# Score matmuls in calls of four heads behind the last turning of a group, in a hybrid attention kernel

## The chip, the cores and the metric

The kernel runs on the 8 cores of one Trainium2 chip. A core has five engines that run beside each other and meet at semaphores: TensorE (matmuls and turnings, called PE in the profile; PEld is its weight loads), VectorE (DVE), ScalarE (ACT), GpSimd (POOL) and SyncE (SP), which here only issues DMAs. The metric is the device time of the slowest core in microseconds, as the median of several runs.

## The reference

Two images of 128 channels and 64x64 tokens go through a hybrid layer. What the change touches is the neighbourhood attention of layer 0, cut to its core:

```python
B, DIM, H, W = (2, 128, 64, 64)
DH, HEADS, K = (32, 4, 7)
# each token looks at a 7x7 window (clipped at the borders)
Kw = kt[:, :, ih, iw, :]
Vw = vt[:, :, ih, iw, :]
attn = jnp.einsum('bnhwd,bnhwijd->bnhwij', q, Kw)
attn = attn + rpb[:, bih, biw][None]
attn = jax.nn.softmax(attn.reshape(Bb, HEADS, Hh, Ww, k * k), -1)
out = jnp.einsum('bnhwij,bnhwijd->bnhwd', attn, Vw)
```

A projection, layer norms and linear layers with residuals follow, then a causal linear attention and a mixture of eight experts, two chosen per token. Everything is float32.

## The kernel before

Four cores share an image. Each does layer 0 for the whole image, and the second half of the work for its own two of eight bands; the cores exchange nothing. So one core's work can be read by itself.

The image is cut into `NBLK` = 8 bands of 8 rows (512 tokens). The attention stage, lines 905 to 1140, takes some 56 to 166 us and walks through `PAIRS` = 64 steps `g`, eight to a band `m`, called s0 to s7 here. A step is one head of half a band: four strips of 8 columns, each with two blocks `t` of 4 rows. Four steps (the four heads, `g % 4`) make a group, and a band has two. Per step:

- TensorE multiplies queries with keys into the PSUM bank `SP[h]` of its head (`scores`, line 1073: matmuls with 32 rows and 32 columns, whose `tile_position` names head and strip).
- VectorE adds the table of biases and takes minima, two operations per step (`score`, line 956), into `S`, a ring of `DEEP` = 5 steps.
- ScalarE takes two exponentials with their sums (`exps`, line 1020).
- VectorE takes the reciprocal (`recip`, line 965), GpSimd multiplies with it into `FR` (line 912).
- TensorE turns the step's probabilities into one of two banks `PP` (`turn`, line 1087), ScalarE copies them to `PT`, and for every fourth step (s3 and s7) VectorE does (`store_pt`, line 945).
- Once per group TensorE multiplies with the values into `OP` (`weigh`, line 1102).

Into the same queues go, once a band: projection (`project`, lines 178 and 184) and second projection (`project_w1`) of the band before, their statistics on VectorE, the first residual (line 213), and the queries of the band after next (`queries`, line 327), which VectorE stores to `Q` (`store_q`, line 333). They share the bank `QP`. The queries wait for the first residual.

The order of each engine is written out by hand, as a loop over `g` with leads and lags. In iteration `g`, VectorE does `recip(g+2)` and `score(g+4)`, ScalarE `exps(g+3)` and the copy of step `g-1`, TensorE the turning of `g`; before it, at even `g`, TensorE issues the scores of steps `g+6` and `g+7`, two heads. Such a score call is 16 matmuls, which the trace shows as 32 records. The copy of step `g-1` on VectorE stands behind `score(g+4)`; turning `g+1` waits for it, since there are only two banks `PP`. Within a band TensorE's order is: scores, turnings s0 and s1, weighing; scores, turnings s2 and s3, projection; scores, turnings s4 and s5, weighing, second projection; scores, turnings s6 and s7, queries.

Of the kernel before, what the change touches and what calls it, by code (L numbers as in the profile page):

```python
# [17 lines left out]
HEADS, DH, K = 4, 32, 7  # L18
# [17 lines left out]
STRIPS = W // QC  # L36
PAIRS = NBLK * STRIPS
# [6 lines left out]
HALF = STRIPS // 2  # L44
PTS = 2 * HEADS

LEAD = dict(scores=6, score=4, exps=3, recip=2)
LAG = dict(pt=1, weigh=2)
VG = BLK // P
SLICES = YH * PW // CHK  # L50
# [12 lines left out]
def wait(eng, sem, value):  # L63

    if value > 0:
        eng.wait_ge(sem, value)

def build(nc, x, xt, kept, prep, rows, rpb, laT, expw, rw, rb, expb, own, out):
    ctx = ExitStack()  # L70
    with ctx:
# [252 lines left out]
        def queries(pe, bank, m):  # L324

            r0 = m * BROWS + PADT
            nc.tensor.matmul(bank[:], WQ[:], Y[:, r0:r0 + BROWS, R:R + W].rearrange("p r (s c) -> p s r c", c=QC),
                             start=True, stop=True).then_inc(q_made, 1)
# [17 lines left out]
        def keys(pe, bank, m):  # L346
            nc.tensor.matmul(bank[:], WK[:], Y[:, m * BROWS + PADT:(m + 1) * BROWS + PADT, R:R + W],
                             start=True, stop=True).then_inc(k_made, 1)
# [485 lines left out]
        with ExitStack() as mem:  # L834
# [59 lines left out]
            def strips_of(g):  # L894

                return range(HALF * (g // HEADS % 2), HALF * (g // HEADS % 2 + 1))
# [51 lines left out]
            @block.vector  # L948
            def _(dve):
                def score(g):  # L950
                    if g < PAIRS:
                        m, h = g // STRIPS, g % HEADS
                        wait(dve, s_made, g + 1)
                        wait(dve, exp_done, 2 * (g - DEEP + 1))
                        for t in range(2):
                            nc.vector.tensor_tensor_reduce(  # L956
                                S[:, g % DEEP, t, :], SP[h][:, t * NK:(t + 1) * NK],
                                tab[:, g // HEADS % 2, row_class(m, t), h, :], 1.0, 3.0e38,
                                ALU.add, ALU.min, smin[:, g % DEEP, t:t + 1]).then_inc(scored, 1)

                def recip(g):
                    if g < PAIRS:
                        wait(dve, exp_done, 2 * (g + 1))
                        wait(dve, normed, g - DEEP + 1)
                        nc.vector.reciprocal(erec[:, g % DEEP, :], esum[:, g % DEEP, :]).then_inc(rec_done, 1)  # L965

                for g in range(LEAD["score"]):
                    score(g)
                    if g == 1:
                        store_q(dve, QP, 1)  # L970
                    if g < LEAD["recip"]:
                        recip(g)
                earlier_out(dve)
                for g in range(PAIRS):
                    m, s = pair(g)
                    recip(g + LEAD["recip"])
                    score(g + LEAD["score"])
                    if s == 0 and 1 <= m < NBLK - 1:
                        wait(dve, s_made, STRIPS * m)
                        store_q(dve, QP, m + 1)  # L980
                    if not on_act(g - LAG["pt"]):
                        store_pt(dve, g - LAG["pt"])

                    if m >= 2 and s == BEFORE[m][0]:
                        sample(dve, 3, m - 2, rT[:, m - 2], "x1_ready")
                    if 1 <= m <= IN_NA and s == 4:
                        sample(dve, 2, m - 1, QP, "p_made")
                    if 1 <= m <= IN_NA and s == 5:
                        gather(dve, 2, m - 1)
                    if m == NBLK - 1:  # L990
                        if s == 4:
                            stats(dve, 4, 0, QP, "u_turned")
                        if s == 5:
                            stats(dve, 2, m - 1, PROJECTED, "p_made")
                        if s == 6:
                            layer_end(dve, QP, 0)
                        if s == 7:
                            stats(dve, 5, 0, xT[:, 0], "t0_ready")
                    if m >= 2 and s == BEFORE[m][1]:
                        gather(dve, 3, m - 2)  # L1000
                    if 1 <= m <= IN_NA and s == 6:
                        first_residual(dve, QP, m - 1)
                    if m >= 3 and s == 1:
                        offset(dve, 3, m - 3)
                    if m == NBLK - 1 and s == BEFORE[m][3]:
                        offset(dve, 3, m - 2)
                for g in range(PAIRS, PAIRS + LAG["pt"]):
                    if not on_act(g - LAG["pt"]):
                        store_pt(dve, g - LAG["pt"])
                first_residual(dve, PROJECTED_W1, NBLK - 2)  # L1010
# [46 lines left out]
            def _(pe):  # L1057
                mm = nc.tensor.matmul

                def scores(g):  # L1060

                    if g < PAIRS:
                        m = g // STRIPS
                        wait(pe, q_ready, m + 1)
                        if m >= NBLK - 2:
                            pe.wait_ge(k_stored, NBLK)
                        wait(pe, scored, 2 * (g + 1 - HEADS + 1))
                        for t in range(2):
                            r0 = BROWS * m + QR * t
                            for j, s in enumerate(strips_of(g)):  # L1070
                                for h in (g % HEADS, g % HEADS + 1):
                                    hs = slice(h * DH, (h + 1) * DH)
                                    ins = mm(SP[h][j * NQ:(j + 1) * NQ, t * NK:(t + 1) * NK], Q[hs, m % 2, 2 * s + t, :],  # L1073
                                             KEY[hs, r0:r0 + KR, s * QC:s * QC + KC], start=True, stop=True,
                                             tile_position=(h * DH, j * NQ))
                                    if t == 1 and j == HALF - 1:
                                        ins.then_inc(s_made, 1)

                def turn(g):
                    wait(pe, normed, g + 1)  # L1080
# [23 lines left out]
                                         tile_position=(0, h * DH))  # L1104
                    ins.then_inc(pv_done, 1)

                for g in range(0, LEAD["scores"], 2):
                    if g == HEADS:

                        queries(pe, QP, 1)  # L1110
                    scores(g)
                pe.wait_ge(q_ready, 2)
                keys(pe, QP, NBLK - 1)
                for g in range(PAIRS):
                    m, s = pair(g)
                    if g % 2 == 0:
                        scores(g + LEAD["scores"])
                    turn(g)
                    if m == 0 and s in LATE_V:

                        pe.wait_ge(k_stored, NBLK)
                        pe.wait_ge(v_stored, LATE_V[s])
                        values(pe, QP, LATE_V[s])
# [740 lines left out]
```

## Time and profile before

| | us |
|---|---|
| median of 3 runs | 273.84 (273.23 to 274.53) |
| the profiled execution | 274.83 |
| its span, slowest core (core 7) | 273.0 |
| spans of the 8 cores | 269.4 to 273.0 |
| TensorE busy in it | 228.5 (84%) |
| VectorE busy | 192.8 (71%) |
| ScalarE busy | 174.7 (64%) |
| GpSimd busy | 152.8 (56%) |

The profile is that of the slowest core. Busy time of an engine is the time in which it has an instruction under way; matmuls overlap, so for TensorE the distance from the start of one block of matmuls to the start of the next says more than the length of either. In a listing in order of time, a bracket gives the idle time ahead of a row and the instruction that ended it.

### The profile page before, as it was taken

What the parts mean: (1) busy time and instruction counts of PE and PEld (TensorE: products, weight loads), DVE (VectorE), ACT (ScalarE), POOL (GpSimd) and SP (SyncE); (2) the same over time, 40 slices, a digit from 0 to 9 for tenths busy, and PEclk for the clock granted to TensorE, in tenths of its full rate; (3) what the DMA queues carried; (4) which work ended last, traced back from release to release, by engine and by line L of the source; (5) the groups of instructions that cost most, each with busy time, mean ns of one, the idle gap of its engine ahead of it and who ended that gap; (6) DMA issues with size and microseconds to landing.
All of it is one profiled execution on the core that took longest, in us unless ns stands there. A gap on an engine that the chain in (4) does not pass through costs nothing. (4 is left out here: it accounts for less than half of the span.)

```text
span 273.0 us, 9118 instructions; the slowest of 8 cores (269.4 to 273.0 us)
## 1 busy us (share of the span) xinstructions
PE 228.5 (84%) x3186; PEld 168.7 (62%) x3186; DVE 192.8 (71%) x1010; ACT 174.7 (64%) x523; POOL 152.8 (56%) x208
## 2 busy tenths in 40 slices
PE   0266598978999999899998888949998887999994
PEld 0264385726686868586867675829887764854341
DVE  0779988245677878878888675885878734766984
ACT  1021288949997978778799945846886555253643
POOL 4264794039667888878797862584544530021453
PEclk9999999999999999999999999997999997999988
DMA  6994135442333322410000000000000000000002
GB/s 141 286 326 140 45 129 174 134 123 74 107 104 87 86 81 76 151 31 4 2 6 4 4 2 0 2 1 1 2 0 4 0 0 0 2 1 0 1 0 78
DMA packets 18867, 16.44 MB, mean 60 GB/s; under 512 B 2869, under 2 KB 17158, under 8 KB 18822
## 3 DMA queue, kind: packets, MB, share of 16 engines
q1 hardware_dynamic: 18688, 15.86, 19.9%
q8 instruction: 25, 0.41, 0.6%
q14 instruction: 20, 0.16, 0.2%
q10 hardware_dynamic: 134, 0.02, 0.1%
HBM read 11.66 MB, written 4.20 MB: 58 GB/s over the span
## 5 line engine op out<-in xcount | busy, mean ns | idle before, releaser
L1020 ACT ACTIVATE E<-S,smin 128x140 f32<-128x140 f32 x128 | 51.1, 404 | 4.4 <-DVE smin L956 3.7
L912 POOL TENSOR_TENSOR FR<-E,erec 128x280 f32<-128x280 f32 x64 | 41.5, 654 | 17.6 <-DVE erec L965 17.1
L169 POOL TENSOR_TENSOR rs<-ve,halfneg 128x4 f32<-128x4 f32 x32 | 33.0, 1030 | 29.9 <-DVE ve L161 29.7
L1087 PE MATMUL PP<-keep,FR 128*112 128x128 f32 (+2 forms) x256 | 36.2, 278 | 3.9 <-DVE PT L945 2.2
L956 DVE CUSTOM_DVE_ANT_0 S<-SP,tab 128x140 f32<-128x140 f32 x128 | 33.0, 295 | 8.1 <-PE SP L1073 7.6
L945 ACT ACTIVATE PT<-PP 112x512 f32<-112x512 f32 x48 | 28.3, 590 | 14.8 <-PE PP L1087 14.8
L1087 PEld LDWEIGHTS PP<-keep,FR 128*112 128x112 f32 (+2 forms) x256 | 26.7, 127 | 12.8 <-issue 6.8
L1073 PE MATMUL SP<-KEY,Q 32*32 32x140 f32 x1024 | 23.4, 288 | 2.5 <-PEq L377 1.2
L1020 ACT ACTIVATION_READ_ACCUMULATOR E<-S,smin 128x1 f32 x128 | 24.5, 192 | 0.0
L1073 PEld LDWEIGHTS SP<-KEY,Q 32*32 32x32 f32 x1024 | 14.0, 103 | 13.1 <-issue 10.8
L965 DVE RECIPROCAL erec<-esum 128x2 f32<-128x2 f32 x64 | 10.2, 160 | 13.0 <-ACT E L1020 12.3
L1102 PE MATMUL OP<-PT,V 112*32 112x64 f32 x1024 | 17.6, 220 | 1.3 <-issue 1.3
L1102 PEld LDWEIGHTS OP<-PT,V 112*32 112x32 f32 x1024 | 15.1, 110 | 4.2 <-issue 4.0
L554 POOL TENSOR_TENSOR trs<-tve,halfneg 128x4 f32<-128x4 f32 x8 | 8.4, 1048 | 10.8 <-DVE tve L722 10.8
L1471 POOL TENSOR_TENSOR half<-prod 128x256 f32<-128x256 f32 x8 | 5.8, 730 | 15.0 <-ACT prod L1509 15.0
L1465 POOL TENSOR_TENSOR rs<-ve,halfneg 128x4 f32<-128x4 f32 x2 | 2.0, 1008 | 21.1 <-DVE ve L1585 21.1
L237 ACT ACTIVATE att<-rT,nb,rs 128x128 f32<-128x128 f32 x32 | 13.7, 484 | 0.0
L358 PEld LDWEIGHTS VP<-WV,Y 128*112 128x112 f32 x72 | 9.7, 191 | 4.1 <-issue 4.0
L158 DVE BATCH_NORM_AGGREGATE mvs<-bn 128x2 f32<-128x6 f32 x128 | 11.8, 153 | 0.2 <-issue 0.2
L279 DVE SCALAR_TENSOR_TENSOR xT<-Z,rs,xT 128x128 f32<-128x128 f32 x28 | 7.9, 344 | 5.2 <-PE Z L184 3.4
L631 DVE BATCH_NORM_STATS2 stat<-att 128x6 f32<-128x512 f32 x8 | 5.1, 685 | 8.7 <-DMA att<-in_x 8.7
L945 DVE COPY PT<-PP 112x512 f32<-112x512 f32 x16 | 10.9, 684 | 0.4 <-PE PP L1087 0.4
(321 smaller groups left out, 602.6 us busy)
## 6 DMA issues: line engine op xcount, KB each, us to landing
V<-values SPq DMA_DIRECT2D x72, 56.0 KB
att<-in_x SPq DMA_DIRECT2D x4, 512.0 KB, 8.9
xT<-in_xt SPq DMA_DIRECT2D x4, 512.0 KB, 13.3
values<-vtok SPq DMA_DIRECT2D x9, 224.0 KB, 3.0
tab<-bias_table SPq DMA_DIRECT2D x8, 210.0 KB
bias_table<-far SPq DMA_DIRECT2D x3, 210.0 KB
EW<-in_expw SPq DMA_DIRECT2D x1, 512.0 KB
out<-oT SPq DMA_DIRECT2D x4, 128.0 KB, 1.8
```

The costliest lines, as they stand in the source:

```text
L158: inc(nc.vector.bn_aggr(mvs[k][:, d, t, :], bn[k][:, d, t, :]), f"mv{k}")
L169: inc(nc.gpsimd.tensor_tensor(rs[k][:, m, :], ve[k][:, m % 2, :], halfneg[:], ALU.pow), f"rs{k}")
L237: inc(nc.scalar.activation(xn[:, m % 2, tile(t)], rT[:, m, tile(t)], ACT.Identity, bias=nb[3][:, m, t:t + 1], scale=rs[3][:, m, t:t + 1]), ...
L358: ins = nc.tensor.matmul(bank[0:CHK, tile(n)], Yflat[:, j * CHK:(j + 1) * CHK], WV[:], start=True, stop=True)
L912: nc.gpsimd.tensor_tensor(frames[:, g % DEEP], E[:, g % DEEP], erec[:, g % DEEP, :].unsqueeze(2).broadcast_to([P, 2, NK]), ALU.mult).then_ ...
L945: ins = nc.scalar.activation(dst, src, ACT.Copy) if on_act(g) else nc.vector.tensor_copy(dst, src)
L956: nc.vector.tensor_tensor_reduce(S[:, g % DEEP, t, :], SP[h][:, t * NK:(t + 1) * NK], tab[:, g // HEADS % 2, row_class(m, t), h, :], 1.0, ...
L965: nc.vector.reciprocal(erec[:, g % DEEP, :], esum[:, g % DEEP, :]).then_inc(rec_done, 1)
L1020: nc.scalar.activation(E[:, g % DEEP, t, :], S[:, g % DEEP, t, :], ACT.Exp, bias=smin[:, g % DEEP, t:t + 1], scale=-1.0, accum_out=esum[:, ...
L1073: ins = mm(SP[h][j * NQ:(j + 1) * NQ, t * NK:(t + 1) * NK], Q[hs, m % 2, 2 * s + t, :], KEY[hs, r0:r0 + KR, s * QC:s * QC + KC], start=Tru ...
L1087: ins = nc.tensor.transpose(PP[g % 2][0:keys_in, at:at + P], FR[:, g % DEEP, begin:begin + keys_in], ident)
L1102: ins = mm(OP[hs, 2 * NQ * s:2 * NQ * (s + 1)], V[:, m + c, s, hs], PT[:, (HEADS * n + h) % PTS, c, :, j * NQ:(j + 1) * NQ], start=c == 0, ...
```

## The change

`scores` no longer takes a step and does two heads, but takes a group `n` and does all four heads: 32 matmuls in one call, into the four banks `SP`. In the innermost loop the heads now run over 0 to 3 for each strip. The semaphore `s_made` counts groups, not steps; it is raised once per call. The call waits until VectorE has read all steps of the group before.

TensorE issues `scores(n+2)` behind the turning of the last step of group `n`, where before two-head calls stood ahead of every second turning. At the start, group 0 is issued, then the queries of band 1, the last band's keys, and group 1.

VectorE does `score(g+4)` and `score(g+5)` at every even step and none at odd ones; at the start it reads four steps and takes the first two reciprocals behind them.

```diff
-LEAD = dict(scores=6, score=4, exps=3, recip=2)
+LEAD = dict(score=4, exps=3, recip=2)
...
-                        wait(dve, s_made, g + 1)
+                        wait(dve, s_made, g // HEADS + 1)
...
-                for g in range(LEAD["score"]):
+                for g in range(HEADS):
                     score(g)
                     if g == 1:
                         store_q(dve, QP, 1)
-                    if g < LEAD["recip"]:
-                        recip(g)
+                for g in range(LEAD["recip"]):
+                    recip(g)
...
                     recip(g + LEAD["recip"])
-                    score(g + LEAD["score"])
+                    if g % 2 == 0:
+                        score(g + LEAD["score"])
+                        score(g + LEAD["score"] + 1)
                     if s == 0 and 1 <= m < NBLK - 1:
-                        wait(dve, s_made, STRIPS * m)
+                        wait(dve, s_made, 2 * m)
...
-                def scores(g):
-
-                    if g < PAIRS:
-                        m = g // STRIPS
+                def scores(n):
+
+                    if n < PAIRS // HEADS:
+                        m = n // 2
...
-                        wait(pe, scored, 2 * (g + 1 - HEADS + 1))
+                        wait(pe, scored, 2 * HEADS * n)
                         for t in range(2):
                             r0 = BROWS * m + QR * t
-                            for j, s in enumerate(strips_of(g)):
-                                for h in (g % HEADS, g % HEADS + 1):
+                            for j, s in enumerate(strips_of(HEADS * n)):
+                                for h in range(HEADS):
...
-                                    if t == 1 and j == HALF - 1:
-                                        ins.then_inc(s_made, 1)
+                        ins.then_inc(s_made, 1)
...
-                for g in range(0, LEAD["scores"], 2):
-                    if g == HEADS:
-
-                        queries(pe, QP, 1)
-                    scores(g)
+                scores(0)
+                queries(pe, QP, 1)
                 pe.wait_ge(q_ready, 2)
                 keys(pe, QP, NBLK - 1)
+                scores(1)
                 for g in range(PAIRS):
                     m, s = pair(g)
-                    if g % 2 == 0:
-                        scores(g + LEAD["scores"])
                     turn(g)
+                    if g % HEADS == 3:
+                        scores(g // HEADS + 2)
```

The places in the order on which the prediction rests are two. The first is TensorE in a middle band, from the turnings of s6 and s7 to those of s0 and s1 of the next band. `x15` and `x31` stand for further matmuls of the same call. Before:

```order
L1073 MATMUL SP<-KEY,Q 32x140 [waits scored,q_ready]
L1073 MATMUL SP<-KEY,Q 32x140 x15
L1087 MATMUL PP<-keep,FR 112x128 [waits pt_ready0,normed]
...
L1087 MATMUL PP<-keep,FR 112x128 [waits pt_ready1,normed]
...
L327 MATMUL QP<-Y,WQ 128x512 [waits x1_ready,q_ready]
L1073 MATMUL SP<-KEY,Q 32x140 [waits scored,q_ready]
L1073 MATMUL SP<-KEY,Q 32x140 x15
L1087 MATMUL PP<-keep,FR 112x128 [waits pt_ready0,normed]
...
L1087 MATMUL PP<-keep,FR 112x128 [waits pt_ready1,normed]
```

The same stretch of TensorE now:

```order
L1088 MATMUL PP<-keep,FR 112x128 [waits pt_ready0,normed]
...
L1088 MATMUL PP<-keep,FR 112x128 [waits pt_ready1,normed]
...
L1075 MATMUL SP<-KEY,Q 32x140 [waits scored,q_ready]
L1075 MATMUL SP<-KEY,Q 32x140 x31
L327 MATMUL QP<-Y,WQ 128x512 [waits x1_ready,q_ready]
L1088 MATMUL PP<-keep,FR 112x128 [waits pt_ready0,normed]
...
L1088 MATMUL PP<-keep,FR 112x128 [waits pt_ready1,normed]
```

Two calls, one ahead of the turnings and one behind the queries, have become one call of twice the matmuls between the turnings and the queries. In the other half of the band it stands in the same way between turning s3 and the projection.

The second place is VectorE in a middle band, iterations s4 and s5 (`BN_STATS` of `bn2` are the statistics of the projection, the rows on `bn3` are left out). Before:

```order
L965 RECIPROCAL erec<-esum 128x2 [waits normed,exp_done]
L956 ISA S,smin<-SP0,tab 128x140 [waits exp_done,s_made]
...
L945 COPY PT<-PP1 112x512 [waits pv_done,p_turned]
L150 BN_STATS bn2<-QP 128x6 [waits mv2,p_made]
...
L965 RECIPROCAL erec<-esum 128x2 [waits normed,exp_done]
L956 ISA S,smin<-SP1,tab 128x140 [waits exp_done,s_made]
...
L158 BN_AGGR mvs2<-bn2 128x2 [waits stats2,ve2]
```

And now:

```order
L965 RECIPROCAL erec<-esum 128x2 [waits normed,exp_done]
L956 ISA S,smin<-SP0,tab 128x140 [waits exp_done,s_made]
...
L956 ISA S,smin<-SP1,tab 128x140 [waits exp_done,s_made]
...
L945 COPY PT<-PP1 112x512 [waits pv_done,p_turned]
L150 BN_STATS bn2<-QP 128x6 [waits mv2,p_made]
...
L965 RECIPROCAL erec<-esum 128x2 [waits normed,exp_done]
L158 BN_AGGR mvs2<-bn2 128x2 [waits stats2,ve2]
```

The reads of a second step (`SP1`) have come ahead of the copy of PT for s3.

## Rows read from the trace of the kernel before

**Rows 1.** The page's first part: busy us (share of span), instructions.

```profile
PE 228.5 (84%) x3186; PEld 168.7 (62%) x3186; DVE 192.8 (71%) x1010; ACT 174.7 (64%) x523; POOL 152.8 (56%) x208
```

**Rows 2.** Busy time by stretch, one band: length, engines' busy us, granted clock, DMA.

```profile
98.72:111.33 12.61, 12.24 (x309) 9.38 (x308) 10.44 (x66) 10.19 (x41) 10.72 (x14) 1.00 0.27 76
```

**Rows 3.** TensorE in order of time, one band: start, length, instruction, [idle before].

```profile
100.40 0.62 PE L1087 MATMUL PP<-keep,FR 128*112 128x128 f32 x4 [0.37 <-DVE PT L945]
100.95 1.10 PE L1102 MATMUL OP<-PT,V 112*32 112x64 f32 x64
101.98 0.72 PE L1073 MATMUL SP<-KEY,Q 32*32 32x140 f32 x32
102.63 1.09 PE L1087 MATMUL PP<-keep,FR 128*112 128x128 f32 x8
103.56 0.38 PE L178 MATMUL QP<-bias,ones 96*128 96x512 bf16 x1
...
105.41 1.09 PE L1087 MATMUL PP<-keep,FR 128*112 128x128 f32 x8
106.43 1.10 PE L1102 MATMUL OP<-PT,V 112*32 112x64 f32 x64
...
108.67 0.73 PE L1073 MATMUL SP<-KEY,Q 32*32 32x140 f32 x32
109.34 1.08 PE L1087 MATMUL PP<-keep,FR 128*112 128x128 f32 x8
110.26 1.15 PE L327 MATMUL QP<-Y,WQ 128*128 128x512 f32 x2
...
113.01 0.62 PE L1087 MATMUL PP<-keep,FR 128*112 128x128 f32 x4 [0.38 <-DVE PT L945]
```

**Rows 4.** VectorE in order of time, same band: two reads, store of Q, copy.

```profile
103.65 0.30 DVE L956 CUSTOM_DVE_ANT_0 S<-SP,tab 128x140 f32<-128x140 f32 x1
103.88 0.30 DVE L956 CUSTOM_DVE_ANT_0 S<-SP,tab 128x140 f32<-128x140 f32 x1
...
111.52 0.75 DVE L333 TENSOR_SCALAR Q<-QP,bq 128x512 f32<-128x512 f32 x1 [0.54 <-PE QP L327]
112.18 0.68 DVE L945 COPY PT<-PP 112x512 f32<-112x512 f32 x1
```

**Rows 5.** Score matmuls under way by stretch within one call; then a halted call.

```profile
101.97:102.04 0.07, 0.06 (x8) 1.00 0.41 124
102.04:102.12 0.08, 0.08 (x8) 1.00 0.49 147
102.12:102.19 0.07, 0.07 (x16) 1.00 0.44 125
...
114.59 0.70 PE L1073 MATMUL SP<-KEY,Q 32*32 32x140 f32 x25
115.73 0.44 PE L1073 MATMUL SP<-KEY,Q 32*32 32x140 f32 x7 [0.44 <-issue]
```

**Rows 6.** In order of time, the start of the stage: TensorE, VectorE's first read.

```profile
56.58 1.26 PE L1073 MATMUL SP<-KEY,Q 32*32 32x140 f32 x64 [1.19 <-PEq L377]
57.39 0.30 DVE L956 CUSTOM_DVE_ANT_0 S<-SP,tab 128x140 f32<-128x140 f32 x1 [7.59 <-PE SP L1073]
...
57.77 1.25 PE L327 MATMUL QP<-Y,WQ 128*128 128x512 f32 x2
```

**Rows 7.** In order of time, around turning s1 of bands 1, 6 and 7.

```profile
71.01 0.60 ACT L945 ACTIVATE PT<-PP 112x512 f32<-112x512 f32 x1
...
75.19 0.62 PE L1087 MATMUL PP<-keep,FR 128*112 128x128 f32 x4 [0.36 <-DVE PT L945]
...
139.09 0.62 PE L1087 MATMUL PP<-keep,FR 128*112 128x128 f32 x4 [0.37 <-DVE PT L945]
...
149.82 0.63 PE L228 MATMUL QP<-keep,att 128*128 128x128 f32 x4 [0.72 <-ACT att L237]
...
151.04 1.09 PE L1087 MATMUL PP<-keep,FR 128*112 128x128 f32 x8
```

## The prediction

> **What bounds the kernel now.** I read the page's first part, then busy time of one steady band of the attention stage, then TensorE and VectorE in order of time, then the start of the stage and its last band. TensorE has the most busy time [rows 1]. The change touches only the attention stage, about 56 to 166 us, eight bands of eight steps s0 to s7. In a steady band (12.61 us from turning s1 to turning s1) TensorE is busy 12.24 us at a granted clock of 1.00, the 2.4 GHz level; VectorE has 10.44, ScalarE 10.19, GpSimd 10.72 [rows 2]. TensorE's rows follow each other without holes but for one: turning s1 waits for VectorE's copy of PT [rows 3]. So the period is TensorE's queue plus that wait. But the others have only 1.9 to 2.4 us of slack in 12.6, so TensorE alone can't give more than that.
>
> Cut the band at the starts in [rows 3]. Turning s1 and weighing 1.58 (100.40 to 101.98), score call 0.65, turnings s2 and s3 0.93, projection and score call 1.85 (so 1.20 + 0.65), turnings s4 and s5 1.02, weighing and second projection 2.24, score call 0.67, turnings s6 and s7 0.92, and 2.75 from the queries (110.26) to the next turning s1 (113.01): 12.61. In the last piece stands the fourth score call of the band, yet it costs nothing there: queries, VectorE's store of Q 1.26 after their start, its copy of PT at 112.18 taking 0.68, turning s1 0.15 behind the copy's end [rows 4] run on beside it. So **three score calls of four are on the path, 1.97 us a band**. The naive count (all calls halved) is too large by the fourth.
>
> **Part 1: one call of four heads, T.** Before, a call is 32 records (two per matmul) and 0.65 us up to the next instruction. Within it eight start in the first 0.07 us, none in the next 0.08, eight more after that [rows 5]: a round of eight, then the array is awaited. Eight is two heads times four strip columns. With four heads sixteen tiles are there, and the idle 0.08 us of a round has room for the other eight starts. The number of rounds stays four, and only the last has eight more starts, some 0.06 us. Lower bound of T: 0.65, a two-head call. Upper bound: 1.19, the 64 records of two calls in a row at the stage's start (56.58 to 57.77) [rows 6]. I take **T = 0.72** (0.65 + 0.06, rounded up), near the lower end, since the gap within a round is seen in a row and the 1.19 holds two calls of eight tiles.
> The Trainium skill, "TensorE: Matmul & The Clock Gate", section on packing small matmuls, says that tiles of different rows and columns run at once, each adding about 4 ns, up to sixteen. By it T would be about 0.68 (an estimate from that page) and the gain half a microsecond more than below. The row shows the same kind of overlap for eight tiles, none here for sixteen.
>
> **Part 2: where the call stands.** It moves from ahead of a turning to behind turnings s3 and s7, four steps at once, and two steps later than before relative to VectorE's reading. VectorE now reads two steps at every even one. Take s4: VectorE's reads of the new scores wait for the call, and behind them on VectorE are queued the copy of PT for s3, then the statistics and all the rest; turning s5 needs that copy. Cost: first read 0.16 behind the call (57.39 minus 56.58 minus 0.65 [rows 6]); four reads at 0.23 (103.65 to 103.88 [rows 4]) are 0.92; copy 0.68; 0.15 to turning s5. That is T + 1.91 after the call's start. TensorE itself would be there after T + 1.20 (projection) + 0.46 (half of a pair of turnings), T + 1.66. So **a new wait of 0.25 us a band** at turning s5. At s0 the same chain ends T + 1.91 after the start of the call, and the queries' chain T + 2.75: hidden, with 0.84 to spare. The Trainium skill, "TensorEngine Tiling (Array Packing)", section "PSUM Bottleneck", warns of just this: tiling quickens TensorE, not the reading of PSUM. The rows bear it out for s5 alone.
>
> New period: 1.58 + 0.93 + T + 1.91 + 0.55 (turning s5) + 2.24 + 0.92 + T + 2.75 = 10.88 + 2T = 12.32, against 12.61. The fourth call is no longer hidden, as all that is left of the four is on the path. **Gain 0.29 a band**, and five such periods lie between turning s1 of band 1 (75.19) and of band 6 (139.09) [rows 7]: 1.45 us.
> I laid the other engines along this period: ScalarE's exponentials for s6 end some 0.3 us before VectorE needs them, the first residual ends some 0.4 us before the queries wait for it, GpSimd is early everywhere. The stall of some 0.8 us in band 4 between 25 and 7 records of a call is one of feeding and I let it stand.
>
> **Part 3: start and end of the stage.** At the start the second half of the group's scores comes sooner, but band 0 is set by ScalarE's queue, whose copy of PT for step 5 (71.01, 0.60 long [rows 7]) is there at the same time. It frees turning s7 at 71.61 + 0.15 = 71.76; with 0.46 and the call, now ahead of the queries, and 2.75, turning s1 of band 1 comes at 74.97 + T = 75.69 against 75.19. **Loss 0.50.** At the end, band 6 has no queries(m+2) and no store of Q. Before: turning s1 of band 6 at 139.09, turning s1 of band 7 at 151.04 + 0.46 = 151.50, in it a wait for ScalarE at 149.82 and a call on the path [rows 7]; 12.41. After: 1.58 + 0.93 + T + 1.91 + 0.55 + 2.24 + 0.92 + T + 1.91 = 10.04 + 2T = 11.48; the old wait lies beside the last call. **Gain 0.93.** Band 7 has no score calls in either kernel, and its TensorE order is the same, so that shift goes on to the stage's end and, as each later stage begins behind it, to the end.
>
> **Sum.** 5 x (1.73 - 2T) + (2.37 - 2T) - (T - 0.22) = 11.24 - 13T; with T = 0.72 it is 1.88 us. The profiled execution took 274.83 (span 273.0), 0.99 above the median of 273.84; against itself it becomes 272.95, against the median **272.0 us**. The sum changes sign at T = 0.865.
>
> **Rivals.**
> - *The array takes eight small matmuls at once, not sixteen* (slower). Place: every four-head call. T is then 1.1 to 1.19, that of two calls in a row; price 11.24 - 13 x 1.19 = -4.2, so 276.9 to 278.1. It decides from T = 0.865. For it: in [rows 6] 64 records over all four heads took 1.19, and no row shows more than eight at once. Against: there the heads came two and two, and eight is exactly the tiles that one call names.
> - *The call is fed too slowly.* In band 4 a call halted after 25 records [rows 5]; if about 25 stand ready and the others come at the mean pace of [rows 6] (1.19 / 64 = 0.019), then the last starts at 0.7 and T is 0.80 to 0.9: gain 0.84 to loss 0.5, some 273.5. Against: before each call now stand two turnings, eight records in 0.92 us, time to refill.
> - *VectorE is later than laid out.* It has 10.44 busy in 12.32 and now waits twice a band for TensorE. Should each of the eleven halves lose another 0.25 us in copies of PT or exponentials that come late, that is 2.75: slower by 0.9, 274.7.
> - *The new wait is not there* (copy and turning overlap better, T at its lower end): 11.24 - 8.6 + 6 x 0.25 = 4.2 faster, 269.6. All 16 calls' saving, 16 x (1.30 - 0.72) = 9.3, would need VectorE and GpSimd to run with almost no slack; 264.5, unlikely.
> - That the change doesn't do what it says: the orders show that it does.
>
> **How the numbers follow.** Forecast (T 0.66 to 0.78, path as laid out, 271 to 273) 0.52; eight at once 0.13; fed slowly 0.12; VectorE later 0.11; no new wait 0.10; all the saving 0.02. The range leaves out eight at once and all the saving: **269.6 to 275.4**. About 0.5%, 1.4 us, is what a measurement of this kernel can tell from no change; the forecast's case gives faster when T is below 0.76, most of it (0.42), and no difference in the rest; with the rivals faster 0.54, same 0.26, slower 0.20.
>
> **What would show it.** A score call in one block of 64 records, 0.72 to the next instruction (1.1 or more: the first rival). TensorE's turning s5 waiting some 0.25 for DVE PT; turning s1 still waiting for DVE PT, the queries to it still 2.75. Period 12.3. Turning s1 of band 1 half a microsecond later than before, last weighing about 1.9 earlier. It would be wrong if turnings wait for GpSimd or for ScalarE's copies in the steady bands, or if the call starts late behind VectorE's reads.

## The result, and the profile after

The changed kernel takes 279.41 us (median; 277.65 to 280.73). Its ratio to the kernel before is **1.018, with a 95% interval of 1.010 to 1.026**: some 4.9 us slower, where 1.9 us faster had been forecast, and outside the range of 269.6 to 275.4. The profiled execution took 277.65 us, its span is 275.9 (core 6). Ratios, and the time given for run 9 below, leave out executions in a slower state of the chip, which the other medians can contain: here one of four, and the median of the fast ones is 278.3.

The page of the changed kernel, its first part (busy us, share of the span, instructions) and three groups (busy us and mean ns of one; idle time before them and what ended it), with two of these groups from the page of the kernel before at the end:

```profile
PE 223.5 (81%) x3186; PEld 165.4 (60%) x3186; DVE 192.2 (70%) x1010; ACT 175.9 (64%) x523; POOL 152.5 (55%) x208
...
L1088 PE MATMUL PP<-keep,FR 128*112 128x128 f32 (+2 forms) x256 | 37.3, 276 | 11.7 <-DVE PT L945 8.2
L956 DVE CUSTOM_DVE_ANT_0 S<-SP,tab 128x140 f32<-128x140 f32 x128 | 31.1, 299 | 18.5 <-PE SP L1075 18.5
...
L1075 PE MATMUL SP<-KEY,Q 32*32 32x140 f32 x1024 | 18.2, 290 | 1.8 <-PEq L377 1.2
```

```profile
L1087 PE MATMUL PP<-keep,FR 128*112 128x128 f32 (+2 forms) x256 | 36.2, 278 | 3.9 <-DVE PT L945 2.2
L956 DVE CUSTOM_DVE_ANT_0 S<-SP,tab 128x140 f32<-128x140 f32 x128 | 33.0, 295 | 8.1 <-PE SP L1073 7.6
```

Against [rows 1] TensorE has 5.0 us less to do, and the program is longer. So the change does what it says and the saving is lost in waits: the turnings wait 8.2 us for VectorE's copies of PT instead of 2.2, and VectorE's reads wait 18.5 us for score matmuls instead of 7.6 (one wait of about 8, at the start of the stage, is in both).

TensorE in order of time, the band that answers to [rows 3] (start, length, instruction, idle before it):

```profile
116.80 0.62 PE L1088 MATMUL PP<-keep,FR 128*112 128x128 f32 x4 [1.17 <-DVE PT L945]
117.36 1.10 PE L1103 MATMUL OP<-PT,V 112*32 112x64 f32 x64
118.39 1.09 PE L1088 MATMUL PP<-keep,FR 128*112 128x128 f32 x8
119.41 1.11 PE L1075 MATMUL SP<-KEY,Q 32*32 32x140 f32 x64
120.45 0.39 PE L178 MATMUL QP<-bias,ones 96*128 96x512 bf16 x1
...
121.57 1.35 PE L1088 MATMUL PP<-keep,FR 128*112 128x128 f32 x8
122.85 1.10 PE L1103 MATMUL OP<-PT,V 112*32 112x64 f32 x64
...
125.97 1.11 PE L1075 MATMUL SP<-KEY,Q 32*32 32x140 f32 x64
127.01 1.25 PE L327 MATMUL QP<-Y,WQ 128*128 128x512 f32 x2
128.10 0.60 PE L1088 MATMUL PP<-keep,FR 128*112 128x128 f32 x4
129.87 0.62 PE L1088 MATMUL PP<-keep,FR 128*112 128x128 f32 x4 [1.17 <-DVE PT L945]
```

VectorE in the same band, the answer to [rows 4]: first read of each group, copies of PT, store of Q:

```profile
120.56 0.30 DVE L956 CUSTOM_DVE_ANT_0 S<-SP,tab 128x140 f32<-128x140 f32 x1 [0.46 <-PE SP L1075]
...
121.46 0.69 DVE L945 COPY PT<-PP 112x512 f32<-112x512 f32 x1
...
127.12 0.30 DVE L956 CUSTOM_DVE_ANT_0 S<-SP,tab 128x140 f32<-128x140 f32 x1 [0.61 <-PE SP L1075]
...
128.37 0.75 DVE L333 TENSOR_SCALAR Q<-QP,bq 128x512 f32<-128x512 f32 x1 [0.26 <-PE QP L327]
129.04 0.68 DVE L945 COPY PT<-PP 112x512 f32<-112x512 f32 x1
```

And busy time by stretch, the same band, the answer to [rows 2]:

```profile
116.80:129.87 13.07, 11.78 (x309) 9.08 (x309) 10.32 (x68) 10.42 (x40) 10.73 (x14) 1.00 0.02 5
```

Four things are to be seen. A four-head call takes **1.04** to the next instruction (119.41 to 120.45), not 0.72. The period is 13.07 instead of 12.61, though TensorE is busy 0.46 less in it (11.78 against 12.24), at the same granted clock of 1.00. The pair of turnings with s5 takes 1.28 (121.57 to 122.85) instead of 1.02: the new wait. From start to start turning s5 comes 0.72 behind s4, and 0.44 where nothing is waited for (run 5), so the wait costs 0.28; the profile lists only 0.12 of it as idle, since matmuls overlap. And turning s1 now waits 1.17 instead of 0.37, for a copy that stands on VectorE behind the store of Q, which waits for the queries; the call ahead of them is now wholly on the path.

The starts of the 64 records of the call at 119.41, in ns from the first, worked out from the trace (the profile shows two records per matmul), beside the 32 of the two-head call of [rows 5]:

```
after:  0 .. 99 (16 records, 7 apart)   147 .. 247 (16, 7 apart)   332
        455 461 477 493 511 527 543 561 577 594 .. 705 (14 records) 721 739 754 772 787 806 822 839
before: 0 .. 47 (8)   148 .. 195 (8)   274 .. 318 (8)   397 .. 441 (8)
```

The array does take sixteen tiles in one round. But after the 32nd record the rounds stop: there is a pause of about 0.2 us with one record in it, and then records come one by one, 12.8 ns apart in the mean (16 for the most part, 8.5 from 594 to 705).

Where the time goes: from the first score matmul to the last record of weighing the stage takes 112.4 us (median of the eight cores), 107.7 before. On the two profiled slowest cores the difference is 4.26: turning s1 of band 1 comes 1.95 later after the first score matmul (which itself starts 0.19 later), the five periods to band 6 are 1.69 longer (65.59 against 63.90), band 6 is 0.32 longer and the rest 0.29 (the sum differs by rounding). No part of the loss lies behind the stage: what follows it takes 106.4 us on the profiled core, 108.0 before, and 105.7 against 106.4 in the median of the cores, which lie some 2 us apart.

### The profile page after: what moved, and what is told of

Read it like the earlier page. It is cut to its first block and busy times, and to the rows that moved or that the text cites. A ratio compares the mean times of both kernels' runs of the same rounds, so it can differ in the third digit from the quotient of the medians.

```text
span 275.9 us, 9103 instructions; the slowest of 8 cores (273.7 to 275.9 us)
## 1 busy us (share of the span) xinstructions
PE 223.5 (81%) x3186; PEld 165.4 (60%) x3186; DVE 192.2 (70%) x1010; ACT 175.9 (64%) x523; POOL 152.5 (55%) x208
## 5 line engine op out<-in xcount | busy, mean ns | idle before, releaser
L1088 PE MATMUL PP<-keep,FR 128*112 128x128 f32 (+2 forms) x256 | 37.3, 276 | 11.7 <-DVE PT L945 8.2
L956 DVE CUSTOM_DVE_ANT_0 S<-SP,tab 128x140 f32<-128x140 f32 x128 | 31.1, 299 | 18.5 <-PE SP L1075 18.5
L1088 PEld LDWEIGHTS PP<-keep,FR 128*112 128x112 f32 (+2 forms) x256 | 27.5, 127 | 21.5 <-issue 10.8
L965 DVE RECIPROCAL erec<-esum 128x2 f32<-128x2 f32 x64 | 9.2, 157 | 16.0 <-ACT E L1022 16.0
L1075 PE MATMUL SP<-KEY,Q 32*32 32x140 f32 x1024 | 18.2, 290 | 1.8 <-PEq L377 1.2
L1075 PEld LDWEIGHTS SP<-KEY,Q 32*32 32x32 f32 x1024 | 11.6, 103 | 7.9 <-issue 6.2
L1470 POOL TENSOR_TENSOR half<-prod 128x256 f32<-128x256 f32 x8 | 5.9, 732 | 13.5 <-ACT prod L1508 13.5
## 6 DMA issues: line engine op xcount, KB each, us to landing
xT<-in_xt SPq DMA_DIRECT2D x4, 512.0 KB, 13.5
```

The costliest lines, as they stand in the source:

```text
L956: nc.vector.tensor_tensor_reduce(S[:, g % DEEP, t, :], SP[h][:, t * NK:(t + 1) * NK], tab[:, g // HEADS % 2, row_class(m, t), h, :], 1.0, ...
L1088: ins = nc.tensor.transpose(PP[g % 2][0:keys_in, at:at + P], FR[:, g % DEEP, begin:begin + keys_in], ident)
```

## The experiments

The theory was **fed too slowly (F)**: the first 32 records of a call stand ready, the others arrive at a pace of their own, so T is 1.04. Its rival was the array's limit (C). Beside them stood the **tie (K)**: VectorE's copies of PT are queued behind instructions that wait for TensorE (the reads, and at s0 the store of Q), so TensorE waits in the end for work of its own. Below, "stage" is from the first score matmul to the last record of weighing and "period" a steady band, both medians over cores. A "halt" is a pause inside a call that nothing in the profile explains, as in [rows 5]. The rows shown are of the slowest core, but for runs 3, 5 and 8 (core 4), 11 (core 1) and 13 (core 6).

**1. The call's heads two and two.**

```diff
-                        for t in range(2):
+                        for pair_of in ((0, 1), (2, 3)):
+                          for t in range(2):
...
-                                for h in range(HEADS):
+                                for h in pair_of:
```

> The changed kernel, but each call issues heads 0 and 1 first and then heads 2 and 3: the same 64 records in the same place, two row groups at a time. Theory F (feeding: 32 records stand ready at a call's start, the others arrive some 16 ns apart, which makes the call of the changed kernel 1.04 us to the next instruction): the eight-wide rounds come on top, a call takes 1.2 to 1.3, the band 13.4 to 13.6 instead of 13.06, the time is 2 to 4 us above the changed kernel. Theory C (the array takes eight small matmuls at once): a call stays at 1.04 and the time is that of the changed kernel. Theory O (the new places and VectorE's order are the whole loss): the time of the changed kernel too.

Measured: 279.83 us, ratio 1.022 (1.013 to 1.030), stage 113.9, period 13.30.

```profile
129.45 1.24 PE L1076 MATMUL SP<-KEY,Q 32*32 32x140 f32 x64
130.62 1.25 PE L327 MATMUL QP<-Y,WQ 128*128 128x512 f32 x2
```

The call takes 1.17, just below the 1.2 to 1.3 that F expected, and the band 13.30, also below its 13.4 to 13.6; the whole is not told apart from that of the changed kernel, where F expected 2 to 4 us more. The 1.04 of C is not what is seen either. Its records start in rounds of eight, as before the change, up to the 33rd, and from there 17 ns apart to the last at 962 ns. The order of heads is worth 0.13 in a call, and in both orders the rounds end at about the same record, not at the same time or tile.

**2. The call cut into its two key blocks** of 32 records, behind turnings s2 and s3 (s6 and s7).

```diff
-                    if g % HEADS == 3:
-                        scores(g // HEADS + 2)
+                    if g % HEADS >= 2:
+                        scores(g // HEADS + 2, (g % HEADS - 2,))
```

> The changed kernel with each call cut by its blocks t: 16 matmuls of all four heads for t=0 behind turnings s2 and s6, 16 for t=1 behind s3 and s7. Theory F: 32 records stand ready each time, so a half takes 0.45 us to the next instruction (two together 0.9, less than 1.04), but turnings that stand alone cost 0.65 in place of 0.5: the band is 13.0 to 13.3, the time within 2 us of the changed kernel. Theory C: a half takes 0.65 like the two-head call before, the band is 13.9 to 14.1, the time 6 us or more above the changed kernel.

Measured: 277.29 us, ratio 1.013 (1.005 to 1.022), stage 111.8, period 13.22.

```profile
119.20 0.53 PE L1075 MATMUL SP<-KEY,Q 32*32 32x140 f32 x32
119.66 0.39 PE L178 MATMUL QP<-bias,ones 96*128 96x512 bf16 x1
...
129.22 0.62 PE L1089 MATMUL PP<-keep,FR 128*112 128x128 f32 x4 [1.17 <-DVE PT L945]
```

A half takes **0.46** (starts 0 to 100 and 148 to 247 ns) where the same number of records over two heads took 0.65. So sixteen tiles at once are real and worth 0.19 for 32 records, when no more than 32 come in a row. Yet the period is no shorter. Two turnings and a call take 2.07 and 2.02 us whether the call stands whole behind them (105.33 to 107.39 in the changed kernel) or is cut (117.59 to 119.66 here), since turnings that stand alone cost more. The wait of turning s1 is as before the cut (1.17), and that of s5 grew by 0.15 (it starts 0.87 behind s4 instead of 0.72), which is the 0.16 of the period.

**3. VectorE reads one step at a time again**, in the changed kernel.

```diff
-                    if g % 2 == 0:
-                        score(g + LEAD["score"])
-                        score(g + LEAD["score"] + 1)
+                    score(g + LEAD["score"])
```

> The changed kernel with VectorE reading one step in every iteration, as before the change. All theories: turning s5 no longer waits for VectorE's copy of PT (0.27 us a band). Theory O (VectorE's reads of two steps are a good part of the loss): the time falls by 1.5 us or more. Theory F: the call behind turning s7 must now wait for the reads of s11, which stand behind the first residual, about 1 us a band, so the time rises by 3 to 6 us.

Measured: 281.62 us, ratio 1.029 (1.020 to 1.038), stage 116.3, period 13.81.

```profile
100.80 1.11 PE L1073 MATMUL SP<-KEY,Q 32*32 32x140 f32 x64 [1.00 <-DVE smin L956]
...
104.69 0.62 PE L1086 MATMUL PP<-keep,FR 128*112 128x128 f32 x4 [1.17 <-DVE PT L945]
```

The wait of turning s5 goes, and the call itself waits 1.00 for the last read of the group before, since all four banks are written at once. So the four-head call needs the reads of two steps: without them the band is 0.75 longer.

**4. The kernel before with the reads of two steps alone.**

```diff
-                    score(g + LEAD["score"])
+                    if g % 2 == 0:
+                        score(g + LEAD["score"])
+                        score(g + LEAD["score"] + 1)
```

> The kernel before with VectorE's part of the change alone: two steps read at every even step, none at odd ones; calls of two heads as before. The copy of PT at s0 waits for the store of Q in any case and at s4 it has 0.3 us to spare, so theory F: the same as before within 0.5 us, band 12.6. Theory O: slower than before by 1.5 us or more.

Measured: 273.42 us, ratio 0.9996 (0.996 to 1.003), stage 107.35, period 12.61. This half of the change costs nothing by itself; the loss comes with the call.

**5 and 6. The copy of PT ahead of the reads and of the store of Q** on VectorE, in the changed kernel (5) and in the kernel before (6).

```diff
                     recip(g + LEAD["recip"])
+                    if not on_act(g - LAG["pt"]):
+                        store_pt(dve, g - LAG["pt"])
 ...
-                    if not on_act(g - LAG["pt"]):
-                        store_pt(dve, g - LAG["pt"])
```

> The changed kernel with one change on VectorE: in iterations s0 and s4 the copy of PT of the step before stands ahead of the reads of the two new steps (and of the store of Q), not behind. Theory F (a call of 64 records costs 1.04, and the rest of the loss is that VectorE's copy waits behind reads that wait for that call): neither turning s1 (1.17 us a band) nor turning s5 (0.27) waits any longer, the band falls from 13.06 to 11.4 to 11.8, the time is 8 to 11 us below the changed kernel and 3 to 6 below the kernel before. Theory L (the other engines, with 10.3 to 10.7 us busy of a band, set in first): band 12.3 or more, the time at or above that before. A call stays at 1.04 in both.

> The kernel before with the same reordering on VectorE: the copy of PT ahead of the read and of the store of Q. Theory F: the hole ahead of turning s1 (0.57 us a band by starts) closes, the band falls from 12.61 to 12.0 to 12.1, the time is 3 to 4 us below before, and four calls of 0.65 on the path leave it 2 to 4 us above the changed kernel with the same reordering. Theory L: the band stays above 12.4.

Measured for 5: 270.65 us, ratio 0.989 (0.982 to 0.996), stage 103.2, period 11.59. For 6: 271.18 us, ratio 0.992 (0.989 to 0.995), stage 104.6, period 12.05. TensorE of run 5 in order of time, with one of ScalarE's copies of PT:

```profile
111.52 1.04 PE L1088 MATMUL PP<-keep,FR 128*112 128x128 f32 x8
112.48 1.10 PE L1103 MATMUL OP<-PT,V 112*32 112x64 f32 x64
113.44 0.58 ACT L945 ACTIVATE PT<-PP 112x512 f32<-112x512 f32 x1
113.52 1.27 PE L1088 MATMUL PP<-keep,FR 128*112 128x128 f32 x8
114.72 1.12 PE L1075 MATMUL SP<-KEY,Q 32*32 32x140 f32 x64
115.77 0.39 PE L178 MATMUL QP<-bias,ones 96*128 96x512 bf16 x1
...
116.89 1.04 PE L1088 MATMUL PP<-keep,FR 128*112 128x128 f32 x8
```

Call and T are as they were (1.05), and both waits are gone: turning s1 starts 0.44 behind s0 instead of 1.77, and s5 0.44 behind s4 instead of 0.72. That is 1.61 a band, and the period fell by 1.47: turning s3 now waits 0.16 (0.65 behind s2 instead of 0.49) for ScalarE's copy of step s1, which ends at 114.02, 0.15 ahead of it. K is shown, and it decides between gain and loss: without the tie the stage of the changed kernel is 1.4 us shorter than that of the kernel before with the same edit, with it 4.7 longer. The whole times of 5 and 6 can't be told apart; 6 had been expected 2 to 4 us above 5. Halts took back part of the gain in run 5 (1.3 us of the five periods on the median core, 0.7 in run 6).

**7 and 8. Half the key columns**, 70 of 140, so half of the scores from the second group on are left out; in the changed kernel (7) and in the kernel before (8).

```diff
-                                    ins = mm(SP[h][j * NQ:(j + 1) * NQ, t * NK:(t + 1) * NK], Q[hs, m % 2, 2 * s + t, :],
-                                             KEY[hs, r0:r0 + KR, s * QC:s * QC + KC], start=True, stop=True,
+                                    ins = mm(SP[h][j * NQ:(j + 1) * NQ, t * NK:t * NK + (NK // 2 if n else NK)], Q[hs, m % 2, 2 * s + t, :],
+                                             KEY[hs, r0:r0 + (KR // 2 if n else KR), s * QC:s * QC + KC], start=True, stop=True,
```

> The changed kernel with score matmuls of half the columns (70 in place of 140) from the second group on: half of the scores is left out. Count of records and order are the same. Theory F (the second half of a call is bound by the arrival of records): a call shrinks by less than 0.15 us, to 0.9 to 1.04. Theory C (bound by the array's time per matmul): it shrinks to 0.6 to 0.7.

> The kernel before, with the second and later groups scoring only 70 of 140 key columns (half of their scores are left out). The two-head call has 32 records and took 0.65 us. If its pace is set by the array (rounds of eight tiles, 126 to 148 ns each for 140 columns), half the columns halve the rounds and the call falls to 0.40 to 0.45. If it is set by the feeding of records, as the 64-record call is from its 33rd record on, the call stays near 0.60 to 0.65.

Measured in two executions each: 7 took 276.65 us, ratio 1.014 (1.008 to 1.021), its call 0.80; 8 took 270.64 us, ratio 0.983 (0.977 to 0.989), its call 0.41 (100.63 to 101.04), period 12.05.

```profile
111.24 0.88 PE L1075 MATMUL SP<-KEY,Q 32*32 32x70 f32 x64
112.04 1.25 PE L327 MATMUL QP<-Y,WQ 128*128 128x512 f32 x2
```

And run 8:

```profile
100.63 0.48 PE L1073 MATMUL SP<-KEY,Q 32*32 32x70 f32 x32
101.04 1.09 PE L1087 MATMUL PP<-keep,FR 128*112 128x128 f32 x8
```

Both expectations for run 7 missed. In its call 32 records start 7 ns apart with almost no rounds, within 187 ns; then comes the pause (33rd at 271, 34th at 332), then mostly 16 ns apart, in places 7, to 660. So the first 32 go faster with half the columns, and a pause stays (0.15 instead of 0.21 behind the 32nd). From the 34th record on, the tail takes 0.33 instead of 0.38, 10.9 ns a record instead of 12.8. Were it paced by the array it should have halved, so it is C for the first half and in the main F for the tail. But the tail isn't one fixed pace of arrival: it depends a little on the width and, by run 1 (16.7 ns a record), on the order. Run 8 says the same of 32 records: their pace is the array's. In its period 0.56 came back of 3 x 0.24 on the path; turning s1 waits 0.61 there instead of 0.37.

**9. Halves around the projection** (one behind turnings s3 and s7, one behind the projection or the queries), with the copy of PT first.

> The changed kernel with the copy of PT first on VectorE, and each call cut by t: the half t=0 behind turning s3 or s7, the half t=1 behind the projection or the queries. Theory F: each half is 32 records that stand ready, 0.46 each, 0.92 in place of 1.04 per group: band 11.2 to 11.6, 0 to 2 us below the changed kernel with the copy first. Against it: VectorE's reads start about 1 us later, and if that makes turnings wait for ScalarE or GpSimd, it is slower than that kernel by 1 us or more.

Measured: 279.5 us, stage 113.6, period 13.5, some 9 us above run 5: the argument against it, named ahead, is what came. What waited between 75 and 140 us (us in all, times, longest):

```profile
ACT E L1022 <- DVE smin L956: 16.8, 13, 2.4
DVE S L956 <- PE SP L1075: 12.1, 10, 1.6
...
PE PP L1089 <- ACT PT L945: 4.7, 10, 0.7
...
PEld PP L1089 <- POOL FR L912: 4.4, 5, 0.9
```

As I read it, the scores are complete too late; ScalarE's exponentials wait for VectorE's reads, and its copies of PT, queued behind them, hold up the turnings, a tie of the same kind on another engine. The waits agree, but no run took that tie away, and GpSimd's products come late as well (last row).

**10 and 12. The two first reciprocals as before**, in the first loop over scores; 12 has the copy of PT first as well.

```diff
-                for g in range(LEAD["recip"]):
-                    recip(g)
+                    if g < LEAD["recip"]:
+                        recip(g)
```

> The changed kernel with the two first reciprocals taken inside the first loop of scores, as the kernel before does. If the order of the reciprocals costs the start of the stage, turning s1 of band 1 comes 0.3 to 0.9 us earlier (77.33 becomes 76.4 to 77.0) and the whole is that much faster. If the start is set by the long call in front of the values and by ScalarE's queue, nothing changes: within 0.3 us of the changed kernel. The steady bands stay at 13.1 either way.

> The changed kernel with VectorE's copy of PT ahead of its reads and the two first reciprocals taken as before. Steady band 11.6 as with the copy alone; if the reciprocals cost the start, the stage is 0.3 to 0.9 us shorter than with the copy alone and the ratio to the kernel before 0.984 to 0.988; if not, 0.988 to 0.991.

Measured for 10: 279.12 us, ratio 1.014 (1.007 to 1.021), stage 113.1, period 13.05. For 12: 270.63 us, ratio 0.983 (0.978 to 0.988), stage 103.4. In both, the start of the stage is longer and not shorter: to turning s1 of band 1 it takes 1.1 more in 10 than in the changed kernel, which neither branch of its expectation had, and 0.56 more in 12 than in 5 (19.78 against 19.22). Why stays open. The ratio of 12 lies where a cost of the reciprocals had been expected, but its stage doesn't, and the intervals of 5 and 12 overlap. So no part of the loss comes from the reciprocals.

**11. Halves of calls as in 2, and the copy of PT first.**

> The changed kernel with VectorE's copy of PT ahead of its reads, and each four-head call cut into its two key blocks behind turnings s2 and s3 (s6 and s7). If only the feeding beyond the first 32 records makes a call slow, two halves of 0.46 take 0.92 against 1.04, and with the tie to VectorE gone this shows in the band: 11.4 to 11.7 against 11.61 of the uncut version, the whole 0 to 1 us faster than it. If the early half makes VectorE or TensorE wait (it needs VectorE's reads of the group before one step sooner), the band is over 11.9 and the whole slower than the uncut one by over 1.5 us.

Measured: **267.33 us, ratio 0.969 (0.963 to 0.976)**, stage 100.8, period 11.42, the same on every core in the bands without a halt (11.41 to 11.46). Two bands by stretch (the columns of [rows 2]), then TensorE in order of time:

```profile
98.60:110.02 11.42, 11.42 (x310) 8.52 (x309) 10.26 (x68) 10.12 (x40) 10.71 (x14) 1.00 0.28 78
110.02:121.44 11.42, 11.39 (x308) 8.42 (x306) 10.05 (x65) 9.92 (x39) 10.40 (x14) 1.00 0.35 93
```

```profile
116.98 0.53 PE L1075 MATMUL SP<-KEY,Q 32*32 32x140 f32 x32
117.44 0.65 PE L1089 MATMUL PP<-keep,FR 128*112 128x128 f32 x4
118.01 0.52 PE L1075 MATMUL SP<-KEY,Q 32*32 32x140 f32 x32
118.47 1.25 PE L327 MATMUL QP<-Y,WQ 128*128 128x512 f32 x2
119.55 1.04 PE L1089 MATMUL PP<-keep,FR 128*112 128x128 f32 x8
```

TensorE is busy without a wait. The bands lie at the lower end of what was expected. The whole is better than expected, since the start gained 0.84 too (next) and halts cost less (0.3 us of the five periods on the median core, 1.3 in run 5). The 0.17 by which the period is shorter than that of run 5 is not the shorter call as such: two turnings and a call took 2.24 and 2.01 there and take 2.07 and 2.02 here, so what is gained is the wait ahead of turning s3, which the first half of the call now fills.

**13 and 14. The call behind turning 3 put behind the block of late values**, in the changed kernel (13), and its half in version 11 (14).

```diff
-                    if g % HEADS == 3:
+                    if g % HEADS == 3 and g != 3:
                         scores(g // HEADS + 2)
 ...
                         values(pe, QP, LATE_V[s])
+                    if g == 3:
+                        scores(2)
```

> The changed kernel, with the one score call behind turning 3 put behind the block of late values that follows it, instead of ahead of it. If the call in front of the values makes ScalarE's store of them late (it waits 1.55 us there, with exponentials and copies of PT queued behind it), turning s1 of band 1 comes 0.8 to 1.1 us earlier against the first score matmul (20.56 us after it becomes 19.5 to 19.8) and the whole is that much faster. If the start waits for the scores themselves, which now come 1.0 us later and with them VectorE's reads, it stays or grows by up to 1.0. The steady bands stay at 13.06.

> The version with halves of calls behind turnings s2 and s3 and the copy of PT first, with the one half behind turning 3 put behind the late values. Steady band 11.42 as without the edit. If the values block still sets the start, the stage is 0.3 to 0.5 us shorter (100.4) and the ratio to the kernel before some 0.001 to 0.002 lower; otherwise the stage is the same within 0.3 us. Either way a second measurement of this layout: 0.963 to 0.976 is expected from the first one.

Measured for 13: 277.64 us, ratio 1.014 (1.010 to 1.018), stage 112.4. For 14: 266.58 us, ratio 0.973 (0.968 to 0.977), stage 100.45. Run 13, ScalarE's store of the values and TensorE's turning 5:

```profile
67.49 0.60 ACT L363 ACTIVATE vlate<-QP 112x512 f32<-112x512 f32 x1 [0.21 <-PE QP L358]
...
70.31 0.62 PE L1088 MATMUL PP<-keep,FR 128*112 128x128 f32 x4 [1.23 <-DVE PT L945]
```

The store waits 0.21 instead of the changed kernel's 1.55. Turning 5 instead waits 1.23 (0.28 there) for a copy of PT, which stands behind the reads of the later scores: the start is 0.4 us longer, so that theory of mine fell. What the start depends on is read from the first record of the weighing behind turning s1 of band 1, us after the first score matmul: before 19.16, after 21.10; copy of PT first 19.75; that and halves of calls 18.91; the kernel before with the copy first 18.61. So of the 1.94 lost, 1.35 is the tie, as in a band, and cutting the calls gives back 0.84 more. Run 14 measures this layout again, with the same band (11.42): its interval and that of 11 overlap, and **11 and 14 are some 3% faster than the kernel before**.

## Why the prediction was wrong

**The size of T (Part 1) is the step that failed.** It took 0.72, and 1.04 to 1.05 was measured, beyond the 0.865 at which the sum changes sign. The step's reading of rounds was right: sixteen tiles fit a round (runs 2, 5 and the record starts). Its error was to let the array alone set the pace of four rounds. Beyond the second round the array wasn't the main limit: behind the 32nd record comes a pause of 0.2 us, and then one record each 12.8 ns in the mean (16.7 in the order of run 1). The range missed it because the upper bound, 1.19 of [rows 6], was given to another rival, and that one was left out of the range.

**The rivals.** *Eight at once* (276.9 to 278.1) was near the measured time for a reason that run 2 refutes. *Fed too slowly* was the right mechanism, with a chance of 0.12, and its size was off: 0.80 to 0.9 from a mean pace and 25 records standing ready. Its argument against, that two turnings give time to refill, fits the first 32 records, which start as fast behind two turnings (changed kernel) as behind one (run 2), and is no help for the other 32. *VectorE later* named the right engine: copies of PT do come late. But not because it has too much to do (run 4: the reads of two steps cost nothing), it is what it waits for.

**Part 2** held where its form is concerned. The new wait at turning s5 was put at 0.25 and is 0.28 from start to start; turning s1 waits as said; the period 10.88 + 2T gives 12.96 with the measured T, against 13.06. The rest is the chain from the queries, 2.86 instead of 2.75: the two records of the queries now take 1.25 where they took 1.15, and the store of Q starts 1.36 behind them instead of 1.26. What the part did not weigh is that the chain at s1 can be cut: with the call ahead of the queries, 1.17 of TensorE's time stood idle behind a copy whose input was long ready: turning s7 stands ahead of the call at 125.97, and the copy of its result starts at 129.04.

**Part 3.** With T = 1.04 the start should lose 0.82 and lost 1.95. It was laid to ScalarE's queue alone; runs 5, 12 and 13 show VectorE's copy of PT behind the waiting reads at work there too. What else holds the start once the copy comes first (19.75 against 18.61 us to that weighing) goes away for the larger part, 0.84, when the calls are cut; by which instruction was not settled. At the end a gain of 0.29 was due with that T, and the profiled core lost 0.32: its call of band 6 halted 0.59 behind 30 records. The cores took 12.04 to 12.76 for that band, against 12.44 before (the prediction's 12.41 puts turning s1 0.46 behind 151.04, and it starts at 151.53); the best agree with the 12.12 of the formula. Band 7, thought unchanged, takes 0.29 more, nearly all of it around turning s5, which starts right behind GpSimd's product for it; why that comes later was not tried.

**Sum.** 11.24 - 13 x 1.04 is -2.3; the profiled cores show -4.3 in the stage. The difference is 1.1 at the start, 0.64 in band 6 and 0.29 in band 7, while the five periods come out as the formula has them.

## What to carry to other kernels

Before pricing a denser packing of small matmuls, read the start of each record: here sixteen tiles at once saved 0.19 us of 0.65 for 32 records in a row, and only 0.13 of 1.17 for 64. To cut a longer run with other work between the parts is worth trying, but count the turnings or other matmuls that then stand alone: here the cut by itself gained nothing in a band, 0.17 us once the copy came first, and 0.84 once at the start of the stage. When an engine's in-order queue holds a short copy whose input is ready, put it ahead of anything that waits for the engine which needs the copy; here that alone was worth 0.56 us a band before the change and 1.47 after, and it decided whether the change paid. A saving on the bounding engine should be priced together with the waits that close a loop through it, not against its busy time.

## What was not expected of the hardware

Sixteen records of fp32 matmuls of 32 rows, 32 columns and 140 elements start 7 ns apart, and the next sixteen follow in the array's next round, 147 ns after the first. Behind them comes one record in about 0.2 us, then one each 12.8 ns in the mean, 16.7 with the heads two and two (1.04 and 1.17 for 64 records) and 10.9 at 70 elements (0.80). The 64 records of a weighing (64 elements each) come in fours 56 ns apart, 14 ns each, all along (117.36 to 118.39) and without such a pause. Some calls also halt for longer, as the one in band 6 above; in the fourth of the five periods most kernels lose time so on some of their cores, nothing on others and up to 4.4 us on one core of run 5. The cause was not looked for.
